# A two-layer graph attention kernel: SyncE's order of transfers, single-column statistics and an earlier rstd

## The edit

SyncE writes p_blocks to DRAM right after the write of x_mid's blocks, ahead of the store of a finished graph and of the reads of xt_mid; the read back of prob stays last. neg_mean and var_eps, one instruction on two columns (128x2) before, are two instructions on one column (128x1) each. var_eps runs between the two halves of the score masking instead of after centring, and rstd (deviation) runs at the end of the slot that sums y, instead of at the beginning of the next one. The second half of the first pair's h moves from slot 8 and the start of slot 9 to slot 9, between its two halves of scores; x of items 10 to 13 is loaded into halves over slots 8 and 9 instead of in 7 and after. The last two graphs of layer 0 are normalised and turned a slot sooner. Item 59's prob is turned at the beginning of slot 60 instead of between the halves of its scores.

```diff
@@ -73,6 +73,7 @@
     QUADS, QUAD = 4, 32
     IN_PLACE = range(0, 57)
     EXTRA = 59
+    BEFORE_LAST_X = (POS[0, B - 2], POS[0, B - 1])
     BY_BLOCKS = [k for k in range(8, 58) if k % 4 in (0, 1)]
     TURNS = [sum(j not in BY_BLOCKS for j in range(k + 1)) for k in range(ITEMS)]
     SCALE = -1.0 / float(D) ** 0.5
@@ -113,7 +114,7 @@
 
     def prompt(j):
 
-        return j > EXTRA
+        return j > EXTRA or j in BEFORE_LAST_X
 
     def normal_early(k):
 
@@ -127,13 +128,17 @@
 
         return y_slot(j) + 1
 
+    def block_slot(j):
+
+        return beta_slot(j) if prompt(j) else beta_slot(j) + 1
+
     def mid_blocks(k):
 
-        return [it for it in at(lambda j: beta_slot(j) + 1, k) if it.layer == 0]
+        return [it for it in at(block_slot, k) if it.layer == 0]
 
     def mid_read(k):
 
-        return [it for it in at(lambda j: max(beta_slot(j) + 1, POS[1, ORDER[j][1]] - 7), k) if it.layer == 0]
+        return [it for it in at(lambda j: max(block_slot(j), POS[1, ORDER[j][1]] - 7), k) if it.layer == 0]
 
     def by_blocks(it):
 
@@ -145,23 +150,22 @@
 
     def next_x(k):
 
-        if k < 7:
+        first = PAIRED.start
+        if k < first - 3:
             return [k + 2]
-        if k == PAIRED.start - 3:
-            return [k + 2, k + 3, k + 4]
+        if k < first:
+            return ([first - 1], [first, first + 1], [first + 2, first + 3])[k - first + 3]
         if k + 4 in PAIRED:
             return [k + 4]
         return [k + 2] if PAIRED.stop <= k + 2 < ITEMS else []
 
     def x_first(n, k):
 
-        if ORDER[n][0] == 0:
-            return k != PAIRED.start - 3
-        return 14 <= n < 60
+        return ORDER[n][0] == 0 or 14 <= n < 60 or n == PAIRED.stop
 
     def next_h(k):
 
-        if k < PAIRED.start - 1 or PAIRED.stop <= k + 1 < ITEMS:
+        if k < PAIRED.start or PAIRED.stop <= k + 1 < ITEMS:
             return k + 1
         return k + 2 if k + 2 in PAIRED else None
 
@@ -410,6 +414,12 @@
                     if mid.b >= 4:
                         wait_items(sp, xt_lo_done, item(POS[1, mid.b - 4]))
                     sp.dma_start(bounce_in[mid.b4], blocks[mid.b2][:]).then_inc(bounced[mid.b4], DMA)
+                if by_blocks(it):
+                    r = rank(it)
+                    sp.wait_ge(p_blocks_done, r + 1)
+                    if r >= 2:
+                        sp.wait_ge(p_lo_done, r - 1)
+                    sp.dma_start(p_bounce_in[r % 2], p_blocks[:]).then_inc(p_bounced[r % 2], DMA)
                 for done in at(beta_slot, k):
                     if done.layer == 1:
                         sp.wait_ge(out_done, done.b + 1)
@@ -422,15 +432,11 @@
                         sp.dma_start(xt_mid[mid.b2][b * QUAD:(b + 1) * QUAD], bounce_out[mid.b4][b]
                                      ).then_inc(turned_loaded[mid.b2], DMA)
                 if by_blocks(it):
-                    i, r = rank(it) % 2, rank(it)
-                    sp.wait_ge(p_blocks_done, r + 1)
-                    if r >= 2:
-                        sp.wait_ge(p_lo_done, r - 1)
-                    sp.dma_start(p_bounce_in[i], p_blocks[:]).then_inc(p_bounced[i], DMA)
-                    sp.wait_ge(p_bounced[i], (r // 2 + 1) * DMA)
+                    r = rank(it)
+                    sp.wait_ge(p_bounced[r % 2], (r // 2 + 1) * DMA)
                     for b in range(QUADS):
-                        sp.dma_start(quads(p_mid[i])[b * QUAD:(b + 1) * QUAD], p_bounce_out[i][b]
-                                     ).then_inc(p_loaded[i], DMA)
+                        sp.dma_start(quads(p_mid[r % 2])[b * QUAD:(b + 1) * QUAD], p_bounce_out[r % 2][b]
+                                     ).then_inc(p_loaded[r % 2], DMA)
 
             run_slots(sp, slot)
 
@@ -579,10 +585,8 @@
                         last = nc.tensor.matmul(ps_sv[it.n2][:, c, :, :], u[:, f, rows], h_and_c(w, k, f),
                                                 start=(i == 0), stop=(i == len(terms) - 1))
                     last.then_inc(sv_psum[c], 1)
-                    if k == PAIRED.start - 2 and c == 0:
-                        project_pair(item(PAIRED.start), 0)
-                    if k == EXTRA + 1 and c == 0:
-                        turn(item(EXTRA))
+                    if k == PAIRED.start - 1 and c == 0:
+                        project_pair(item(PAIRED.start + 1), 1)
 
             def turn(it):
 
@@ -629,7 +633,7 @@
             def slot(k):
                 it = item(k)
                 for old in turned(k):
-                    if k == old.n + 2 and not by_blocks(old):
+                    if (k == old.n + 2 or old.n == EXTRA) and not by_blocks(old):
                         turn(old)
                 project_next(k)
                 if k == 1:
@@ -778,10 +782,8 @@
                     if k == LAST and c == 1:
                         high_half_of_last(0)
                     last = nc.scalar.activation(v_hi[it.n3][:, c, :], ps_sv[it.n2][:, c, 1, :], ACT.Copy)
-                    if k == PAIRED.start - 2 and c == 0:
-                        high_half_of_h(item(PAIRED.start), PAIRED.start)
-                    if k == EXTRA + 1 and c == 0:
-                        high_half_of_pt(item(EXTRA))
+                    if k == PAIRED.start - 1 and c == 0:
+                        high_half_of_h(item(PAIRED.start + 1), PAIRED.start + 1)
                 last.then_inc(v_hi_done, 1)
                 if k == LAST:
                     high_half_of_last(1)
@@ -846,8 +848,10 @@
             def variance(it):
 
                 wait_items(dve, square_done, it)
-                nc.vector.tensor_scalar(var_eps[it.n2][:], square_sum[it.n2][:], D * EPS, None,
-                                        ALU.add).then_inc(var_done, 1)
+                for c in range(LC):
+                    last = nc.vector.tensor_scalar(var_eps[it.n2][:, c:c + 1], square_sum[it.n2][:, c:c + 1], D * EPS,
+                                                   None, ALU.add)
+                last.then_inc(var_done, 1)
 
             def centre(it, k):
 
@@ -898,8 +902,8 @@
                                                           ALU.mult, ALU.add, accum_out=y_sum[it.n2][:, c:c + 1])
                 last.then_inc(y_done, 1)
                 wait_items(dve, y_done, it)
-                nc.vector.tensor_scalar(neg_mean[it.n2][:], y_sum[it.n2][:], -1.0 / D, None,
-                                        ALU.mult).then_inc(mean_done, 1)
+                mean_of(it, 0)
+                mean_of(it, 1).then_inc(mean_done, 1)
 
             def mean_of(it, c):
 
@@ -932,14 +936,13 @@
                     if k == old.n + 1 and old.n != EXTRA:
                         low_half_of_pt(old)
                 mask_scores(it, 0)
-                if k == PAIRED.start - 2:
-                    low_half_of_h(item(PAIRED.start), PAIRED.start)
-                if k == EXTRA + 1:
-                    low_half_of_pt(item(EXTRA))
+                if k == PAIRED.start - 1:
+                    low_half_of_h(item(PAIRED.start + 1), PAIRED.start + 1)
+                for old in summed(k):
+                    variance(old)
                 mask_scores(it, 1)
                 for old in summed(k):
                     centre(old, old.n)
-                    variance(old)
                 if k == LAST:
                     low_half_of_last(0)
                 if k == 2:
@@ -1082,8 +1085,6 @@
 
             def slot(k):
                 it = item(k)
-                for old in normal_early(k):
-                    deviation(old)
                 for n in next_x(k):
                     if x_first(n, k):
                         low_half_of_x(item(n))
@@ -1092,15 +1093,19 @@
                         low_half_of_pt(old)
                 if k == 0:
                     scale_gamma(0)
+                for old in at(beta_slot, k):
+                    if prompt(old.n):
+                        add_beta(old)
                 bias_of_x(it, k)
                 for old in at(beta_slot, k):
-                    add_beta(old)
+                    if not prompt(old.n):
+                        add_beta(old)
                 for n in next_x(k):
                     if not x_first(n, k):
                         low_half_of_x(item(n))
                 if k == 3:
                     scale_gamma(1)
-                for old in normal_late(k):
+                for old in summed(k):
                     deviation(old)
 
             run_slots(pool, slot)
```

## The program it belongs to

```python
Q = x @ Wq
K = x @ Wk
V = x @ Wv
sc = jnp.einsum('bld,bmd->blm', Q, K) * scale
mask = adj == 0
sc = jnp.where(mask, -jnp.inf, sc)
all_inf = jnp.all(mask, axis=-1, keepdims=True)
sc = jnp.where(all_inf, 0.0, sc)
w = jax.nn.softmax(sc, axis=-1)
out = jnp.einsum('blm,bmd->bld', w, V)
y = x + out @ Wo + bo
return layer_norm(y, gamma, beta)
```

## Baseline

| what | before |
|---|---|
| time, median of 3 runs (lowest to highest) | 437.71 us (435.74 to 440.95) |
| the profiled execution: its own time | 433.63 us |
| the profiled execution: its span | 431.8 us |
| mean granted TensorE clock, share of full speed | 0.976 |
| PE matmul busy | 397.3 us, 92% |
| DVE busy | 369.4 us, 86% |
| ACT busy | 320.5 us, 74% |
| POOL busy | 322.5 us, 75% |

### One profiled run, no edit

One profiled execution on the slowest core, in us unless ns is written; L12 is line 12 of the kernel. 1 busy time (PEld: TensorE's weight loads), 2 busy tenths in 40 slices (PEclk: granted clock), 3 DMA queues, 4 the chain that ended last, 5 costly groups with the idle time before them and its releaser, 6 DMA issues. The chain is left out here.

```text
span 431.8 us, 8220 instructions
## 1 busy us (share of the span) xinstructions
PE 397.3 (92%) x2202; PEld 343.9 (80%) x2202; DVE 369.4 (86%) x1102; ACT 320.5 (74%) x963; POOL 322.5 (75%) x287
## 2 busy tenths in 40 slices
PE   8999988979899998989999898999999798999892
PEld 7989977868787887878888787887878687878781
DVE  2578976978898998988999998899999887989897
ACT  3467766768777887867878796878879676887783
POOL 1555774976887888787888878778897776877673
PEclk9999998989999999999999998999999899999998
DMA  8971443465636555562655556365556224241212
GB/s 262 342 247 52 146 140 129 153 182 173 184 131 188 168 168 171 178 194 101 198 161 173 170 162 196 113 195 166 180 179 193 84 92 130 82 150 63 97 65 84
DMA packets 79694, 67.40 MB, mean 156 GB/s; under 512 B 6944, under 2 KB 72224, under 8 KB 79648
## 3 DMA queue, kind: packets, MB, share of 16 engines
q1 hardware_dynamic: 79648, 66.87, 49.2%
HBM read 43.25 MB, written 23.59 MB: 155 GB/s over the span
## 5 line engine op out<-in xcount | busy, mean ns | idle before, releaser
L579 PE MATMUL ps_sv<-hc_hi,xt_lo 128*128 128x512 f32 x252 | 99.3, 394 | 0.0
L579 PE MATMUL ps_sv<-hc_lo,xt_hi 128*128 128x512 f32 x252 | 98.3, 390 | 0.0
L579 PE MATMUL ps_sv<-hc_hi,xt_hi 128*128 128x512 f32 x252 | 98.2, 390 | 0.0
L773 ACT ACTIVATE prob<-ps_sv,neg_max 128x256 f32<-128x256 f32 x128 | 60.7, 474 | 44.9 <-DVE neg_max L882 44.4
L1080 POOL TENSOR_TENSOR rstd<-var_eps,minus_half 128x2 f32<-128x2 f32 x64 | 45.1, 706 | 45.1 <-DVE var_eps L849 42.0
L734 ACT ACTIVATE normal<-centred,rstd 128x256 f32<-128x256 f32 x124 | 56.3, 505 | 23.8 <-POOL rstd L1080 22.9
L882 DVE CUSTOM_DVE_ANT_0 ps_sv<-ps_sv,mask 128x256 f32<-128x256 f32 x128 | 53.3, 433 | 15.1 <-PE ps_sv L579 14.1
L833 DVE TENSOR_TENSOR hc_lo<-ps_h,hc_hi 128x512 fp32r<-128x512 f32 x62 | 42.2, 680 | 19.1 <-ACT hc_hi L685 18.4
L579 PEld LDWEIGHTS ps_sv<-hc_hi,xt_hi 128*128 128x128 f32 x252 | 47.4, 188 | 10.2
L579 PEld LDWEIGHTS ps_sv<-hc_hi,xt_lo 128*128 128x128 f32 x252 | 47.5, 188 | 9.8
L579 PEld LDWEIGHTS ps_sv<-hc_lo,xt_hi 128*128 128x128 f32 x252 | 47.5, 188 | 9.6
(11 more groups left out here) (158 smaller groups left out, 1175.4 us busy)
## 6 DMA issues: line engine op xcount, KB each, us to landing
xt_in<-in_x_t_dram SPq DMA_DIRECT2D x32, 256.0 KB, 3.3
adj_in<-in_adj_dram SPq DMA_DIRECT2D x32, 256.0 KB, 4.0
x_in<-in_x_dram SPq DMA_DIRECT2D x32, 256.0 KB, 3.8
bounce<-blocks SPq DMA_DIRECT2D x32, 256.0 KB, 2.5
xt_mid<-bounce SPq DMA_DIRECT2D x128, 64.0 KB, 2.3
out_dram<-x_out SPq DMA_DIRECT2D x30, 256.0 KB, 2.2
p_bounce<-p_blocks SPq DMA_DIRECT2D x26, 256.0 KB, 2.4
w_WvT<-p_bounce SPq DMA_DIRECT2D x52, 64.0 KB, 2.0
```

The costliest lines, as they stand in the source:

```text
L579: last = nc.tensor.matmul(ps_sv[it.n2][:, c, :, :], u[:, f, rows], h_and_c(w, k, f), start=(i == 0), stop=(i == len(terms) - 1))
L773: last = nc.scalar.activation(prob[it.n2][:, c, :], ps_sv[it.n2][:, c, 0, :], ACT.Exp, scale=-1.0, bias=neg_max[it.n2][:, c:c + 1], accum_ ...
```

## Expected

The prediction took TensorE, 92% busy mid-kernel, to set the time; 14 us from waits for pt_lo and 2 us from hc_lo made 16: 437.7 - 16 = 421.7, say 422 us, range 413 to 432.

## Timing with the edit

Change in run time: -5.6%.

| | before | after |
|---|---|---|
| median | 438.44 us (4 runs, 435.74 to 440.95) | 414.35 us (4 runs, 411.61 to 415.43) |
| ratio, 95% interval | 1 | 0.9442 (0.9365 to 0.9519) |
| profiled execution, span | 431.8 us | 409.8 us |
| mean granted TensorE clock | 0.976 | 0.994 |

The kernel is 24.1 us faster. Some executions of the same kernel run some 2% longer at a lower clock; medians are over all executions, ratios leave these out. Two lines of the page of the changed kernel: busy time by engine, and in 40 slices of the span the granted clock in tenths.

The account below looks back on a forecast made before the run.

Parts of the forecast that it names:

- the statistics: Single columns on DVE: var_eps from 0.513 us to 0.3 at most, some 14 us over 64 items, counted as nothing directly.
- the first pair's h: Moving h of the first pair should remove most of TensorE's single 2.3 us wait for hc_lo; counted as 2 us.
- The write ahead of the store and the xt_mid reads: Mid-kernel, items turned through DRAM: write some 1.5 us sooner, winning 14 us of TensorE's 16.7 us waits for pt_lo.
- rstd a slot sooner: Lets ACT reach the normalisation, and pt_hi behind it, without a wait; needed for the 14 us, no gain counted directly.
- The way to the other side: Store and xt_mid reads too late for ACT and POOL: 1.9 us per four slots, 443 us; slower by over 1%: 0.04.

## Looking back

### Why the prediction was right, and what its sum left out

The forecast was 422 us (413 to 432), 16 us faster; measured were 414.35 us, 24.1 us faster, ratio 0.9442 (0.9365 to 0.9519). The main cause is two parts of the change that open one gate after the other on the way from prob to pt_lo, for which TensorE waits: that wait fell from 16.7 to 2.1 us. SyncE's earlier write of p_blocks is worth 14.0 us alone (424.06 us) and 18.7 us on top of the rest (433.0 against 414.35 us). neg_mean and var_eps on single columns are worth 14.9 us with the rest of the change in place (429.22 us with two columns in one instruction). That 414.35 us still lies in the range, close to its lower end, is partly luck: the sum had no term for the statistics and none for the clock, and its 2 us for the first pair's h didn't come.

**The write ahead of the store and the xt_mid reads, counted as 14 us.** Right in size: with that order alone the kernel was 14.0 us faster. The path was not all as told. Over the 13 items with k mod 4 = 1, the ones TensorE waited for, the write went out 0.20 us after p_blocks was ready, not 2.36, and the read back started 3.46 us after it, not 4.87, so 1.4 us sooner as forecast. But pt_lo was ready only 0.5 us sooner (10.02 after 10.52), since ACT, which waited for the transfer before, now came late itself. TensorE's wait for pt_lo fell by 8.4 us in that run, not by 14; that the total still came to the 14 us forecast is in part luck. Between the two profiled executions, 9.1 us apart, all of TensorE's waits fell by 5.7 us and its busy time, in which the clock shows, by 3.4 us.

**The clock, not in the sum.** At the five longest waits in the middle of the kernel before, 1.85 to 2.55 us each, the granted clock fell to 0.50 and stood there for some 3 us. The mean clock was 0.976 before (431.8 x 0.024 = 10.4 us lost), 0.991 with the write alone (3.8 us lost) and 0.994 as changed (2.5 us lost). With these waits went the slow stretches behind them: by the mean clock 7.9 us of the 22.0 us between the two spans. The forecast priced the waits by their own length.

**The statistics, counted as nothing because "DVE isn't the limit".** This is the step that failed. Put back in the changed kernel they cost 10.9 us (425.26 us). The forecast saw that var_eps takes 0.513 us for two numbers per partition where two single-column instructions need 0.3 us at most, but not why, nor what stands behind it in VectorE's queue. An instruction on two columns that starts while GpSimd runs one ends when GpSimd's ends: in one slot neg_mean took 1.29 us that way; mask (held in its turn, 1.52 us), hc_lo and the masking of the scores came behind it, and ACT stood idle for 1.48 us before prob. With the two-column form put back into the changed kernel ACT waited 11.4 us for neg_mean instead of 1.7, and TensorE 8.4 us for pt_lo instead of 2.1 and 5.0 us for hc_lo instead of 1.8. As long as the write was late, most of that time was hidden: the statistics alone brought 4.6 us (433.46 us). Such instructions need not be the busiest engine's work to count; it is enough that they stand in front of what the others wait for.

The Trainium skill has the mechanism in "SBUF — State Buffer", section "SBUF: two separate sides": VectorE in a mode that uses two ports, and GpSimd, take a shared pair of SBUF ports as an exclusive lock, and the one that comes second blocks until the other's instruction ends. The trace agrees, for VectorE as the second: with two columns back a var_eps that started while GpSimd's x_out ran took 1.00 us and ended 0.03 us after it. Which mode an instruction ran in no trace here names.

**rstd a slot sooner, which the 14 us were said to need.** Not so: with var_eps behind the centring and rstd at the start of the next slot again, the single columns kept, the kernel took 416.0 us, ratio 0.9477 (0.9419 to 0.9536), within the interval of the whole change, though ACT then waits 21.6 us for rstd.

**The first pair's h, counted as 2 us.** About nothing. The change without the statistics took 425.26 us and the order of transfers alone 424.06 us, so all the other parts together bring no gain there. TensorE's wait for hc_lo went from 2.3 to 1.8 us, and a new wait of 2.2 us came, for item 59's prob at the start of slot 60.

**The way to the other side.** The prediction feared that the store and the xt_mid reads would come too late, at 1.9 us per four slots, a price that it took from no row. That didn't happen: ACT waited 1.7 us for xt_mid before and 4.6 us after, in three waits, and TensorE's waits for GpSimd's xt_lo went from 2.0 to 3.0 us in all.

Open: the write and the statistics weren't tried together without the other parts. So it isn't shown that these bring nothing once both gates are open. The single columns weren't tried without the rest of the change, neg_mean and var_eps weren't parted, and how much of the 1.7 us for the earlier rstd is real wasn't settled.

### What to carry to other kernels

A queue of transfers in program order is a place to look for a late start: list what stands ahead of the transfer for which the critical wait is, and put it first if the others have slots to spare. Then look for the next gate, since removing one wait shows the one behind it; take the spread of an instruction's length (0.15 us against 1.3 us for the same two numbers) as a sign that it may be held by another engine, compare its end with the ends of that engine's instructions, and change its form. When you price long waits of TensorE, look in the trace for stretches at half clock behind them: here they came after the five longest waits of the kernel before, but not after the wait of 2.2 us that the change brought.

### What the runs showed of the hardware

In the kernel before, 105 of the two-column instructions (neg_mean and var_eps, between 60 and 400 us) can be laid beside GpSimd's in the timelines. 52 started while a GpSimd instruction ran: they took 0.77 us on average and ended 0.02 us (median) after it. The other 53 took 0.16 us on average, 0.17 at most. In the changed kernel a pair of single columns took 0.21 us on average, beside GpSimd (91 pairs) or not (24 pairs).

mask, 128x512 from int32 in SBUF to bf16, is held too and was not changed. In the changed kernel 28 of the 32 started while a GpSimd instruction ran: they took 1.11 us on average and ended 0.28 us (median) after it; the other four took 0.41 us. Its mean rose from 540 to 1020 ns, 15 us more of VectorE's time, as it now more often meets a running GpSimd instruction. So the hold was moved in part and not removed; what it would bring to free mask of it wasn't tried. With var_eps and rstd back in their old places and the single columns kept, mask took 637 ns on average, and that kernel, at 416.0 us, wasn't faster than the changed one.

The Trainium skill says in "VectorE: DVE Perf Modes", section "What auto-detection actually checks", that the two-port mode is taken by operations with a single source if source and destination are in SBUF and their outermost dimensions, those of size one left out, are both even or equal. That the 128x2 forms and mask are held agrees with it. That the 128x1 form isn't held (156 ns at most in 256 instructions, with GpSimd 79% busy) is what the runs here add.
